# Local attention with a pooled remote branch, then a quantised MLP: the remote branch moved into the slots of the local attention

## The edit

There is one pass for the attention. Tile by tile, in the same slots, x is loaded, normalised and transposed; the remote branch is made there too. The pooled keys of 16 latents and 8 heads (128 rows, a block) are multiplied into wgq, and the pooled values into r_out_w; so the scores of a block come from xn by 8 matmuls, and the remote output from the normalised weights by one matmul of each block and 128 features. A tile has as many blocks as latents that it may see: one to four. The weights wgk, wgv, wgq (transposed) and r_out_w are loaded through one buffer, stored as bf16, and loaded again for each tile. The factors (gate over sum) are stored to DRAM and read back with every row repeated over 64 partitions, in place of the matmuls with selection matrices. Gates and sums share one PSUM buffer of four blocks of 32 rows. The masking of local weights skips blocks that need none. The remote output of a tile is read by VectorE from PSUM in the mixing. The transposed xn and the remote output are no longer stored. Both matrices of the first MLP block go through DRAM; the MLP's products use five PSUM buffers; the remote output and w_out of the last tile are made between the first MLP steps.

```diff
-            for j in range(NJ):                       # first pass
...
-                for oc in range(4):
-                    u = junit["gq", j, oc] = nextj()
...
+            def latent_part(kind, j):
...
+                for c in range(8):
+                    r = 32 * (c % 4)
+                    mm = t.matmul(u.ap[r:r + 32, :], a(A_XP + c * 32, 32), a(A_WS + c * 512, 512),
+                                  start=(c < 4), stop=(c >= 4))
+            def latent_keys(j):
...
+                for c in range(8):
+                    for b in range(4):
+                        mm = t.matmul(S1.ap[:, c * 128 + b * 32:c * 128 + b * 32 + 32],
+                                      a(A_WS + b * 1024 + c * 128, 128), a(A_GKV + b * 32, 32),
+                                      start=True, stop=True)
+            def latent_values(j):
...
+                for hf in range(2):
+                    for b in range(4):
+                        mm = t.matmul(S1.ap[32 * b:32 * b + 32, hf * 512:hf * 512 + 512],
+                                      a(A_GKV + 128 + b * 32, 32), a(A_WS + b * 1024 + hf * 512, 512),
+                                      start=True, stop=True)
+            def latent_scores(j, c):
...
+                for d in range(8):
+                    mm = t.matmul(u.ap, a(A_WQK + c * 1024 + d * 128, 128), xt(j, d), start=(d == 0), stop=(d == 7))
+            def rout(j, oc):
...
+                u = junit["ro", j, oc] = nextj()
...
+                for c in range(T + 1):
+                    mm = t.matmul(u.ap, a(A_GR + c * 1024 + oc * 128, 128), a(eof(j, c), 512),
+                                  start=(c == 0), stop=(c == T))
             def attend(g):
...
-                for n, (kc, q0, nq, col) in enumerate(segs):
-                    for hh in range(2):
-                        mm = t.matmul(UD.ap[64 * hh:64 * hh + 64, q0 * 128:(q0 + nq) * 128],
-                                      OHD[:, p * 64:p * 64 + 64], a(pb + hh * 1536 + col, nq * 128),
-                                      start=(n == 0 and p == 0), stop=(n == len(segs) - 1 and p == 7))
+                        for hh in range(2):
+                            r = 32 * (2 * hh + half)
+                            o = (q0 - 2 * half) * 128
+                            mm = t.matmul(UD.ap[r:r + 32, o:o + nq * 128], cst(C_OH + p * 32, 32),
+                                          a(pb + hh * 1536 + col, nq * 128), start=False,
+                                          stop=(p == 7 and n == len(pieces[half]) - 1))
-            def bcast(g):
...
-                for side in range(2):
-                    mm = t.matmul(S1.ap[:, side * 512:side * 512 + 512],
-                                  SEL[:, (2 * p + side) * 128:(2 * p + side) * 128 + 128], a(A_F, 512),
-                                  start=True, stop=True)
+            for g in range(8 * NJ):                   # TensorE's slot
+                j, p = divmod(g, 8)
+                if g in DQAT:
+                    lora(DQAT[g])
+                if g + 2 < 8 * NJ:
+                    if (g + 2) // 8 > 0:
+                        project("k", wk, g + 2)
+                    project("q", wq, g + 2)
+                gates(g)
+                if turn_at(g) is not None:
+                    turn(turn_at(g), S1)
+                if p == 5:
+                    latent_values(j)
+                if g == 2 or (p == 0 and j):
+                    latent_turn(j)
+                if p < 4:
+                    values(j, p, 1)
+                elif j + 1 < NJ:
+                    values(j + 1, p - 4, 0)
+                n = resid_at(g)
+                if n is not None:
+                    wout(n // 4, 2 * (n % 4))
+                if g == 2 or (p == 0 and j):
+                    latent_keys(j)
+                if n is not None:
+                    wout(n // 4, 2 * (n % 4) + 1)
+                for jj, oc in routs_at(g):
+                    rout(jj, oc)
+                for jj, c in s_chunks(g):
+                    latent_scores(jj, c)
...
+                if g + 1 < 8 * NJ:
+                    scores_a(g + 1)
+                    scores_b(g + 1)
+                attend(g)
+                if g + 1 < 8 * NJ:
+                    scores_c(g + 1)
             def mix(g):                               # VectorE
...
-                v.tensor_tensor(o, S1.ap[:, 0:512], o, op=ALU.mult)
-                v.tensor_tensor(r, S1.ap[:, 512:1024], r, op=ALU.mult).then_inc(S1.drained)
+                v.wait_ge(ld_fb[g % 3], 32 * (g // 3 + 1))
+                v.wait_ge(UO.drained, UO.nth["av", g])
+                v.tensor_tensor(o, o, fl, op=ALU.mult)
+                v.wait_ge(u.filled, u.nth["ro", j, p])
+                v.tensor_tensor(fr, u.ap.rearrange("p (f t) -> p f t", f=2), fr, op=ALU.mult).then_inc(u.drained)
                 v.drain()
-                v.tensor_tensor(a(A_MIX + (j % 2) * 4096 + p * 512, 512), o, r, op=ALU.add).then_inc(mixed)
+                v.tensor_tensor(o, o, fr, op=ALU.add).then_inc(mixed)
+            for g in range(8 * NJ):                   # VectorE's slot
+                j, p = divmod(g, 8)
+                if p == 0 and j >= 1:
+                    factor_a(j - 1)
...
+                if norm_at(g) is not None:
+                    stats_l(norm_at(g))
+                mask_a(g)
+                if g in DQAT:
+                    dequant_w(DQAT[g])
+                if p >= 1 and turn_at(g - 1) is not None:
+                    pool_l(turn_at(g - 1))
...
+                for jj, oc in routs_at(g):
+                    mix(8 * jj + oc)
+                if resid_at(g) is not None:
+                    jj, sub = divmod(resid_at(g), 4)
+                    resid(jj, 2 * sub)
+                    resid(jj, 2 * sub + 1)
...
+            def load_fb(g):                           # the factors of a slot, SyncE's queue
...
+                for hh in range(2):
+                    src = rows[hh][:, p, :].unsqueeze(0)
+                    q.dma_start(dst[64 * hh:64 * hh + 64], src.broadcast_to((64, 2, 512))
+                                ).then_inc(ld_fb[g % 3], 16)
```

More of the change, by code:

```diff
@@ L190, in build_program @@
         ld_s = [sem(f"ld_s{p}") for p in range(2)]
-        st_w1 = sem("st_w1")
+        st_w = sem("st_w")
+        ld_w0 = [sem(f"ld_w0{p}") for p in range(2)]
         ld_w1 = sem("ld_w1")
@@ L256, in pe, with turn @@
         def pe(t):
[L257 to L272, removed]
+            def turn(m, u):
+                t.wait_ge(xn_done, m + 1)
+                if m == 0:
@@ L273, in turn @@
                     t.wait_ge(ld_idn, 16)
-                k = u.take("tp", j, n)
+                junit["tp", m] = u
+                k = u.take("tp", m)
                 if k:
                     t.wait_ge(u.drained, k)
[L277 to L280, removed]
-                                      start=True, stop=True)
@@ L373, in project, with values @@
+            def values(j, tc, hf):
+                tp = junit["tp", 4 * j + tc]
+                t.wait_ge(tp.drained, tp.nth["tp", 4 * j + tc])
+                u = junit["v", j, tc, hf] = nextj()
+                k = u.take("v", j, tc, hf)
                 t.wait_ge(u.drained, k)
                 for c in range(8):
-                    mm = t.matmul(u.ap, w(c, p * 128, 128), xt(j % 2, c), start=(c == 0), stop=(c == 7))
+                    mm = t.matmul(u.ap, xt(j, c, tc * 128, 128), wv(c, hf * 512, 512),
+                                  start=(c == 0), stop=(c == 7))
+                mm.then_inc(u.filled)
@@ new lines, in gates @@
+            def gates(g):
+                j, p = divmod(g, 8)
+                if p == 0:
+                    k = UD.take("d", j)
+                    if k:
+                        t.wait_ge(UD.drained, k)
+                for half in range(2):
+                    for hh in range(2):
+                        r = 32 * (2 * hh + half)
+                        mm = t.matmul(UD.ap[r:r + 32, 256:512], cst(C_GZ + p * 64 + hh * 32, 32),
+                                      a(qof(g) + half * 256, 256), start=(p == 0), stop=False)
+                mm.then_inc(z_done)
@@ new lines, in latent_turn @@
+            def latent_turn(j):
+                for kind in ("gk", "gv"):
+                    u = junit[kind, j]
+                    t.wait_ge(u.drained, u.nth[kind, j])
+                u = junit["sel", j] = nextj()
+                k = u.take("sel", j)
+                t.wait_ge(u.drained, k)
+                for b in range(8):
+                    o = A_PK + b * 128
+                    mm = t.matmul(u.ap[:, b * 32:b * 32 + 32], a(o, 128), cst(C_SEL, 32), start=True, stop=True)
+                mm.then_inc(u.filled)
@@ L466, in wout @@
                 for c in range(8):
[L467 to L477 removed]
+                    mm = t.matmul(u.ap, a(omof(j, c) + sub * 128, 128), wo(c, hf * 512, 512),
@@ new lines, in lora @@
+            def lora(n):
+                i, c = DQ[n]
+                if n in (0, 16, 32, 40):
```

(181 more changed lines are left out.)

1385 lines of the change are left out of this document (631 added, 754 removed).

## The program it belongs to

```python
# attention on xn = layernorm(x); 16 heads of 64, window 256; 64 latents, each the mean of 32 tokens
Q, K, V = xn @ wq, xn @ wk, xn @ wv
local = window_softmax(Q, K, V)                  # causal, the last 256 keys
GQ = xn @ wgq                                    # 8 latent heads of 64
GK, GV = pool32(xn @ wgk), pool32(xn @ wgv)
lp  = softmax(where(latent <= token // 32, GQ @ GK.T / 8, -inf))
rem = (lp @ GV) @ r_out_w                        # 512 -> 1024
gl, gr = sigmoid(Q . gate_local), sigmoid(Q . gate_remote)      # per head and token
x = x + (gl * local + gr * rem) @ w_out
# MLP on h = layernorm(x): three blocks of
y = gelu(layernorm(qlora(h, 2*blk)));  h = qlora(y, 2*blk + 1) + h
# qlora: 4-bit weights with scales in groups of 16, plus a rank 32 product
x = x + h
```

## The kernel as it stood

| | |
|---|---|
| time, median of 3 runs | 1741.26 us (1738.14 to 1861.91) |
| profiled execution, span of the slowest core (core 1) | 1732.3 us |
| spans of the eight cores | 1723.0 to 1732.3 us |
| busy: TensorE, VectorE, ScalarE | 90%, 62%, 50% |
| chain that ended last: PE, VectorE, DMA, issue | 66%, 11%, 8%, 5% |
| mean granted TensorE clock | 0.98 |
| read from and written to DRAM | 123.91 MB, 52.43 MB |

### One profiled run, no edit

One profiled execution on the slowest core, in us unless ns is written; L12 is line 12 of the kernel. 1 busy time (PEld: TensorE's weight loads), 2 busy tenths in 40 slices (PEclk: granted clock), 3 DMA queues, 4 the chain that ended last, 5 costly groups with the idle time before them and its releaser, 6 DMA issues.

```text
span 1732.3 us, 26788 instructions; the slowest of 8 cores (1723.0 to 1732.3 us)
## 1 busy us (share of the span) xinstructions
PE 1567.3 (90%) x9106; PEld 728.2 (42%) x9106; DVE 1071.3 (62%) x1545; ACT 860.9 (50%) x1256; POOL 107.9 (6%) x191
## 2 busy tenths in 40 slices
PE   2699899998999999999854889999999999999997
PEld 1344444444444444444421334444444444444443
DVE  3777740345565565656565666767667675766756
ACT  1466654755555555545440255554555555455442
POOL 3102000000000000000000001010100100000000
PEclk9899999999999999999987989999999999999999
DMA  9999146111223243322477392121211211132323
GB/s 149 171 191 200 60 159 127 47 48 39 70 71 89 71 110 90 74 68 68 91 122 163 85 154 56 37 61 34 54 42 31 59 49 46 37 110 78 122 94 134
DMA packets 100563, 154.18 MB, mean 89 GB/s; under 512 B 46816, under 2 KB 58512, under 8 KB 97232
## 3 DMA queue, kind: packets, MB, share of 16 engines
q0 software_dynamic: 34096, 63.85, 20.7%
q1 hardware_dynamic: 66336, 88.62, 18.1%
HBM read 123.91 MB, written 52.43 MB: 102 GB/s over the span
## 4 chain that ended last, share of the span: by engine, by line
PE 66%; DVE 11%; DMA 8%; issue 5%; DVEq 5%; ACT 3%; SPq 1%; POOL 0%; ACTq 0%; POOLq 0%
PE ps L551 18%; PE ps L375 11%; PE ps L576 7%; PE ps L477 6%; PE ps L467 5%; DMA AR<-x_in 4%; PE ps L581 4%; PE ps L294 3%; DMA AR<-scT 3%; PE ps L387 2%; PE ps L416 2%; DVEq L973 2%; DVE WA L850 2%; PE ps L425 2%; PE ps L453 2%
## 5 line engine op out<-in xcount | busy, mean ns | idle before, releaser
L697 ACT ACTIVATE AR<-ps 128x1024 bf16<-128x1024 f32 (+2 forms) x192 | 181.6, 974 | 118.0 <-PE ps L387 117.5
L551 PE MATMUL ps<-WA,WB 128*128 128x512 bf16 x1024 | 228.6, 384 | 7.1 <-DVE AR L948 3.8
L375 PE MATMUL ps<-XT,WA 128*128 128x512 bf16 x1024 | 231.1, 379 | 0.0
L779 ACT ACTIVATE AR<-AR,LNB,LNG 128x512 bf16<-128x512 bf16 x192 | 145.7, 806 | 163.7 <-DVE AR L1049 163.5
L1038 DVE TENSOR_TENSOR AR<-AR 128x512 bf16<-128x512 bf16 x192 | 81.4, 425 | 189.6 <-ACT AR L763 187.5
L763 ACT ACTIVATE AR<-ps,CB 128x512 bf16<-128x512 f32 x192 | 128.7, 683 | 139.8 <-PE ps L551 139.4
L551 PEld LDWEIGHTS ps<-WA,WB 128*128 128x128 bf16 x1024 | 100.7, 99 | 130.4 <-issue 14.2
L375 PEld LDWEIGHTS ps<-XT,WA 128*128 128x128 bf16 x1024 | 96.1, 98 | 122.6 <-issue 13.6
L467 PE MATMUL ps<-WA,AR 128*128 128x512 bf16 x512 | 127.0, 395 | 22.0 <-DVE AR L948 20.8
L905 DVE TENSOR_TENSOR AR<-AR,MLOC 128x3072 bf16<-128x3072 bf16 x48 | 84.3, 1757 | 79.0 <-ACT AR L697 79.0
L581 PE MATMUL ps<-XT,AR 128*128 128x512 bf16 x512 | 122.5, 383 | 11.7 <-DVE AR L1073 7.9
(11 more groups left out here) (140 smaller groups left out, 2039.3 us busy)
## 6 DMA issues: line engine op xcount, KB each, us to landing
AR<-scT POOLq DMA_DIRECT2D x48, 512.0 KB, 8.0
AR<-x_in POOLq DMA_DIRECT2D x64, 256.0 KB, 7.9
y<-AR SPq DMA_DIRECT2D x32, 512.0 KB, 3.2
xnT<-XT SPq DMA_DIRECT2D x8, 1024.0 KB, 10.4
remT<-AR SPq DMA_DIRECT2D x8, 1024.0 KB, 7.8
XT<-xnT SPq DMA_DIRECT2D x8, 1024.0 KB, 6.0
AR<-remT SPq DMA_DIRECT2D x64, 128.0 KB, 3.2
x<-AR SPq DMA_DIRECT2D x32, 256.0 KB, 3.2
```

What stands on the lines that cost most here:

```text
L375: mm = t.matmul(u.ap, w(c, p * 128, 128), xt(j % 2, c), start=(c == 0), stop=(c == 7))
L551: mm = t.matmul(u.ap, wmat(2 * k3, c, oc * 128, 128), rt(tt, c), start=(c == 0), stop=(c == 7))
L697: s.activation(dst[:, :, col + lo:col + hi], src[:, :, lo:hi], AF.Exp, scale=ISQ).then_inc(u.drained)
L779: s.activation(yb, yb, AF.Gelu, bias=LNB[:, 8 * i + c:8 * i + c + 1], scale=LNG[:, 8 * i + c:8 * i + c + 1]).then_inc(g_done)
```

## A guess before measuring

TensorE was taken to set the pace before the change; 1741 - 128 + 32 + 15 - 30 - 12 = 1618 us, predicted as 1615 us, range 1545 to 1695.

## Timing with the edit

Run time went down by 4.3%.

| | before | after |
|---|---|---|
| time, median | 1738.14 us (5 runs) | 1661.95 us (5 runs) |
| ratio to before, 95% interval | 1 | 0.9566 [0.9542, 0.9589] |
| profiled execution, span of the slowest core | 1732.3 us | 1660.4 us |
| busy: TensorE, VectorE, ScalarE | 90%, 62%, 50% | 89%, 59%, 49% |
| mean granted TensorE clock, slowest core | 0.981 | 0.956 |

The changed kernel is 76 us faster.

What follows compares the result with a forecast made beforehand.

Steps and rivals of the forecast that it cites:

- the first pass goes, smaller products come: Attention, TensorE: 32 us a tile gone and 16 us come, so 16 us a tile, 128 us less over eight tiles.
- waits in the tiles: Attention slots: more hand-overs through two J buffers, which VectorE now also frees; charged 4 us a tile, 32 us.
- the start: First slot needs about 7.6 MB, 51 us, about the loss of before; four latent weights through one buffer add 15 us.
- between attention and MLP: The 80 us there held 40 us of TensorE work; most of that hole is filled, 30 us back.
- the MLP: A step takes 30.2 us for about 29 us of matmuls; its five output buffers may give 12 us.
- the folding of the keys: Added TensorE work in each attention tile: 32 short matmuls, 2.0 us.
- The sums of the weights: Attention, in blocks of 32 output rows: perhaps 1.5 us less a tile, an estimate.
- the right places: Slower case: 64 slots each wait 5 us on mixing, J buffers or factors' transfers; 320 us, about 1900 us; slower 0.05.

## Review

### Why the prediction was right in its direction and range, and which of its sizes were off

The forecast was 1615 us with a range of 1545 to 1695 us. Measured were 1662 us: 76 us gained where 123 us were expected by the sum. The profiled spans, 72 us apart, give each term its size; time lost is idle time and the cost of a lower clock together:

| term, us | forecast | measured |
|---|---|---|
| the first pass goes, smaller products come | -128 | -109 work, -23 waits |
| waits in the tiles | +32 | +83 |
| the start | +15 | +32 |
| between attention and MLP | -30 | -29 |
| the MLP | -12 | -26 |
| together | -123 | -72 |

**Main cause: TensorE has less to do in the attention, 109 us less at full clock** (909.9 us before, 801.0 us after, up to the fourth MLP step). The remote branch's two large products shrink from 64 matmuls of 512 columns a tile to 40 on average, and the spreading of gates and sums, 16 matmuls a tile, leaves TensorE. At 0.216 us a matmul these are 5.2 and 3.5 us a tile, an estimate; no run separates the pieces. That most of such work is time was tested by putting work back: 95 us of unused matmuls in the slots made the kernel 74 us slower. Over six tiles they cut TensorE's idle time by 18 us and the cost of the lower clock by 9 us.

**The 128 us for the pass that goes** came out as time, but not all of it is work. The forecast counted the first pass with its full period of 25.5 us a tile. From 70 to 245 us of the kernel before, TensorE lost 23 us, some 3 us a tile, to waits for VectorE and ScalarE and to the clock; these went with the pass, besides 109 us of work. The price of a 512-column matmul held (13.81 us for 64, before and after); the folding of the keys, 32 short matmuls, took 1.06 us where 2.0 us were charged. The sums of the weights went from 12 matmuls and 0.66 us a slot to 16 matmuls and 0.44 us, 1.8 us a tile where 1.5 us were estimated. The Trainium skill ("TensorEngine Tiling (Array Packing)", section "Theoretical Speedup") allows up to four times where the small dimension is at most 32 and up to two times where it is at most 64; the trace agrees in direction, with 1.5 times between the two.

**The waits in the tiles** are the step that failed. The forecast charged 4 us a tile for more hand-overs, on top of 3 us already there in the second pass, about 7 us in all. From 245 to 877 us, six tiles, TensorE was idle for 67 us and lost 23 us to the lower clock: 15 us a tile. The second pass of the kernel before had lost 25 us in all; the changed kernel lost 99 us from 165 to 877 us and, by the forecast's own 7 us a tile, some 9 us before that. These are 83 us more, where 32 us were forecast. The forecast named the right places (buffers that VectorE frees, the factors' transfers), but took the number of hand-overs for the price. A large part of the price was made by the order of VectorE's and SyncE's queues: a reciprocal of 3.35 us, with the products behind it, ahead of two additions that free buffers, and a store behind six loads. Moving the reciprocal and its products behind the additions alone took the kernel from 1662 to 1638 us; moving the store ahead alone took it to 1650 us; both, with another order of loads at the start that gained nothing, to 1621 us. What was left, 41 us of idle time in six tiles, wasn't taken apart by a run.

**The clock** wasn't in the forecast. After a gap of 3.3 us TensorE worked on at a granted clock of 0.60 to 0.72, that is, partly at 1.2 GHz. Between 245 and 860 us, idle time included, the kernel before spent only 2.4 us at the lower clock; the changed kernel 58 us, 41 us with the reciprocal moved, 24 us with both moves. The clock cost 30 us more than before, up to the fourth MLP step, and it came with the gaps. The Trainium skill ("TensorE: Matmul & The Clock Gate", section "What's actually happening") says that "the default state is throttled, and activity releases the throttle"; the runs agree: added matmuls, 95 us of them, brought the cost of the lower clock in six tiles from 18.2 to 9.6 us.

**The start** was put at 15 us and cost about 32 us more than before. From 0 to 165 us the changed kernel's TensorE lost 83 us (70 us idle, 12 us of clock); some 9 us of it are counted above, with the tiles worked by then; before, the first 70 us lost 42 us. The four latent weights do follow one another as forecast, but w_out also loaded ahead of the second scales, which took 27.5 us to land. Loading the latent weights into four places put rows of x behind them for 34 us instead, and w_out, loaded later, held rows of x for 32 us. How short the start could be is open.

**Between attention and MLP** the forecast of 30 us held: 65 us lost there before (867 to 1065 us, idle and clock), 36 us after (877 to 1019 us).

**The MLP** gave 26 us and not 12, which hid part of the miss in the tiles: a step went from 30.2 to 28.9 us, in the third block from 31.3 to 29.85 us. TensorE's waits there fell from 21.2 to 4.4 us, and the rank 32 products, whose pairs of matmuls now read different partitions, took 6 us less (16.8 us before, 10.9 us after), which the forecast hadn't counted. With the old buffers and the old wait for all gelus put back, the kernel took 1686.5 us, 24.6 us more, with 28 us of waits. The forecast's own 29 us of matmuls in a step of 30.2 us had left room for 1.2 us a step, 29 us in 24 steps; it had taken less than half.

### What to carry to other kernels

Count a stage's work from its matmuls, and carry its waits in a term of their own: the old waits go with the old stage, and the new slots bring others. When work moves into slots that several in-order engines share, look in each engine's queue for a long instruction or a row of transfers ahead of the one that frees a buffer: two reorderings here, 12 and 24 us alone, were worth about half of what the whole change had gained. Price a gap of TensorE with the lower clock that follows it: the 16.3 us of waits that moving the reciprocal took away gave 24 us.

### What was not expected of the hardware

Slots with more TensorE work ran at a higher clock: with 23.8 us and 95 us of it added, the lower clock cost 13.5 and 9.6 us in six tiles where it had cost 18.2 us. A load of 256 KB that is usually there 5.6 us after its issue took 32 us behind one of 2 MB in the same queue. A reciprocal of 128 x 512 in float32 takes VectorE 3.35 us, against 0.69 us for an addition from PSUM of the same shape.
